# Feature network on one core: three more pairs of tiles change their way of computing, a deeper raw ring and a rearranged tail

## The chip, the cores and the metric

The kernel runs on one core of one Trainium2 chip. The metric is the device time of one execution in microseconds (us). Before the change three executions took 115.75, 115.13 and 115.68 us; their median is 115.68 us.

## What is computed

```python
def _L0_rec_ref(white_features, black_features, side_to_move, W_ft, W1, b1, W2, b2, W3, b3):
    # B = 512, IN = 5120, H = 256; W1 is 32 x 512, W2 32 x 32, W3 1 x 32
    wh = jnp.clip(white_features @ W_ft.T, 0.0, 1.0)
    bh = jnp.clip(black_features @ W_ft.T, 0.0, 1.0)
    x = jnp.concatenate([wh, bh], axis=1)
    x = jax.nn.relu(x @ W1.T + b1)
    x = jax.nn.relu(x @ W2.T + b2)
    evaluation = x @ W3.T + b3
    return evaluation * side_to_move[:, None]
```

All inputs are float32. Nearly all the work is the two products with `W_ft` (5120 deep, 256 wide, for 2 x 512 rows).

## The kernel before

The host lays the weights and both sides' features side by side in `packed`: 5120 rows of 256 + 512 + 512 columns. The depth is cut into 40 tiles of 128 rows, taken as 20 pairs. One raw tile is 640 KB.

**Precision.** TensorE multiplies in float32r. Each operand is therefore split into a high part (rounded, ScalarE, `split_high`) and a low part (what was lost, VectorE, `split_low`), and each product is made from three matmuls: high x high, high x low, low x high. `raw`, `high` and `low` are rings of 8 tiles.

**Three kinds of pair.** The string `PAIRS` gives each of the 20 pairs a letter.

- C: both tiles are multiplied plainly, 12 matmuls of 512 columns each (`tile`, line 453), 24 for the pair. VectorE makes both low parts in one instruction of 2560 columns (line 385).
- S: the pair is taken as a 2 x 2 block product and done in seven products instead of eight (Strassen-Winograd), 21 matmuls (`seven`, line 494). VectorE makes the sums of blocks (`make_sums`, line 315), ScalarE rounds them (`split_sums`), VectorE makes their low parts (line 375). The sums have two buffers. Four of the products (P1, P5, P6, P7) are collected in banks of their own, and the rest goes straight to the four accumulators `acc[0]` to `acc[3]`. The first product, P1, and P2 (which goes to `c11`) need the tiles alone; P5 and P7 need the first part of the sums, P6 and the last two products the second.
- D: as C, but the low part of the features is not made by VectorE: ScalarE writes the negated rounded features to `low` (line 282), and a DMA of GpSimd's queue adds the raw features from memory to it (line 258, `accum_op`, 512 KB). VectorE makes only the low part of the weights (512 columns, line 380). TensorE waits for `raw_added` before such a tile.

Before the change the 20 pairs are `CCCCSCCSDSSDSCDSCSSC`: 8 are S, 3 are D.

**Order of the work.** Every engine walks the pairs in order; ScalarE takes a D pair that follows an S pair ahead of rounding that pair's sums. SP's queue issues the raw loads; tile t waits until the low part of tile t - 8 is made (line 229). ScalarE writes tile t to `high` only when TensorE is done with tile t - 7 at the latest (`tile_used`, line 281). GpSimd's queue issues the accumulating transfers in order, each behind the wait for its negated tile, and behind them the 16 small parameter loads (line 262).

**The tail.** After the 19th pair VectorE combines P1, P5, P6, P7 into four common sums (lines 391 to 396) and takes the accumulator of the last group into the fourth (line 401). Meanwhile TensorE does the last pair group by group, a group being one side and one half of the hidden units (`grouped`, line 541), the last group in two halves of 256 columns into two banks of its own. VectorE adds each group to its common sum (line 408) and clips it to 0..1 (line 413), and TensorE multiplies by `W1` in quarters of the batch (`layer1`, line 552). Layers 2 and 3 and their biases follow.

```python
    dve.wait_ge(tile_used, 2 * LAST)
    dve.wait_ge(shared_made, 3)
    nc.vector.tensor_tensor(shared[:, 3, :], acc[3][:, :], shared[:, 3, :], ALU.subtract)
```

Of the kernel before, what the change touches and what calls it, by code (L numbers as in the profile page):

```python
# [23 lines left out]
ROW = H + SIDES * BATCH  # L24
RING = 8
TURNS = KT // RING
# [11 lines left out]
PAIRS = "CCCCSCCSDSSDSCDSCSSC"  # L38
# [24 lines left out]

PARAMS_AFTER = 2 * RING
# [43 lines left out]
def feature_net_kernel(  # L108
# [16 lines left out]
    assert KT % RING == 0 and RING % 2 == 0 and SEVENS[0] >= RING // 2 and SEVENS[-1] < LAST  # L125
# [5 lines left out]
    with ctx:  # L131
# [17 lines left out]
        clipped = sb("clipped", [P, GROUPS, BATCH])  # L149
        shared = sb("shared", [P, GROUPS, BATCH])  # L150
        u2 = sb("u2", [P, BATCH])
# [25 lines left out]
        raw_loaded = [sem(f"raw_loaded{s}") for s in range(RING)]  # L177
# [11 lines left out]
        shared_made = sem("shared_made")  # L189
        added = sem("added")  # L190
# [4 lines left out]
        clip_done = sem("clip_done")  # L195
        l1_done = sem("l1_done")
# [8 lines left out]
        def loaded(t):  # L205

            turn, s = divmod(t, RING)
            return (turn if s < len(ARRIVALS) else turn + 1) * 16
# [11 lines left out]
        @block.sync  # L220
        def _(sync):
            for s, arrivals in enumerate(ARRIVALS):
                for i, cols in enumerate(arrivals):
                    sync.dma_start(raw[:, s, cols], packed_v[:, s, cols]).then_inc(piece_loaded[s][i], 16)
            for s in range(len(ARRIVALS), RING):
                sync.dma_start(raw[:, s, :], packed_v[:, s, :]).then_inc(raw_loaded[s], 16)
            for t in range(RING, KT):

                sync.wait_ge(low_ready, split_through(t - RING))
                if transferred(t - RING):  # L230

                    sync.wait_ge(negated, transfers_through(t - RING))
                sync.dma_start(raw[:, t % RING, :], packed_v[:, t, :]).then_inc(raw_loaded[t % RING], 16)
# [12 lines left out]
        PARAMS = 16 * len(param_loads)  # L246

        @block.gpsimd
        def _(gpsimd):
            nc.gpsimd.memset(w2_diag[:, :], 0.0).then_inc(consts_set, 1)  # L250
            nc.gpsimd.memset(w3_diag[:, :], 0.0).then_inc(consts_set, 1)
            nc.gpsimd.memset(ones_row[:, :], 1.0).then_inc(consts_set, 1)

            gpsimd.wait_ge(consts_set, 3)
            for t in range(RING, KT):
                if transferred(t):
                    gpsimd.wait_ge(negated, transfers_through(t))
                    gpsimd.dma_start(low[:, t % RING, BOTH], packed_v[:, t, BOTH],  # L258
                                     accum_op=ALU.add).then_inc(raw_added[t % RING], 16)
            gpsimd.wait_ge(tile_used, PARAMS_AFTER)  # L260
            for dst, src in param_loads:
                gpsimd.dma_start(dst, src).then_inc(params_loaded, 16)

        @block.scalar
        def _(act):
            def split_high(s, cols):
                nc.scalar.activation(high[:, s, cols], raw[:, s, cols], ACT.Copy).then_inc(high_ready, 1)  # L267
# [7 lines left out]
            def split_pair(p):  # L275
                for t in (2 * p, 2 * p + 1):
                    s = t % RING
                    act.wait_ge(raw_loaded[s], loaded(t))

                    act.wait_ge(tile_used, t - RING + 1)  # L280
                    if transferred(t):
                        nc.scalar.activation(low[:, s, BOTH], raw[:, s, BOTH], ACT.Copy,  # L282
                                             scale=-1.0).then_inc(negated, 1)
                    split_high(s, columns(t))

            def split_sums(k):
                b = k % SUM_BUFS
                if k >= SUM_BUFS:

                    act.wait_ge(tile_used, 2 * SEVENS[k - SUM_BUFS] + 2)  # L290
                for cols, made in zip(SUM_PARTS, PART_MADE):
                    act.wait_ge(sum_made, k * SUM_STEPS + made)
                    nc.scalar.activation(sums_high[:, b, cols], sums[:, b, cols],  # L293
                                         ACT.Copy).then_inc(sums_high_ready, 1)
# [15 lines left out]
        def _(dve):  # L310
            def split_low(s, cols):
                nc.vector.tensor_tensor(low[:, s, cols], raw[:, s, cols], high[:, s, cols].bitcast(f32),  # L312
                                        ALU.subtract).then_inc(low_ready, 1)

            def make_sums(k):

                b = k % SUM_BUFS
                u = 2 * SEVENS[k] % RING
                v = u + 1

                def step(cols, in0, in1, op):
                    dst = sums[:, b, cols]
                    nc.vector.tensor_tensor(dst, in0, in1, op).then_inc(sum_made, 1)  # L323

                for t in (2 * SEVENS[k], 2 * SEVENS[k] + 1):
                    dve.wait_ge(raw_loaded[t % RING], loaded(t))

                t13 = sums[:, b, 0:2 * BATCH].rearrange("p (i n) -> p i n", i=2)
# [4 lines left out]
                s31 = sums[:, b, S3.start:S1.stop].rearrange("p (i n) -> p i n", i=2)  # L333
# [6 lines left out]
                step(T2, sums[:, b, T3], raw[:, u, WHITE], ALU.add)  # L340

                dve.wait_ge(sum_made, k * SUM_STEPS + 2)
                step(S2, sums[:, b, S1], raw[:, u, UPPER], ALU.add)

                dve.wait_ge(sum_made, k * SUM_STEPS + 3)
                step(T4, raw[:, v, WHITE], sums[:, b, T2], ALU.subtract)

                dve.wait_ge(sum_made, k * SUM_STEPS + 4)
                step(S4, raw[:, v, UPPER], sums[:, b, S2], ALU.add)
# [12 lines left out]
            for p in range(RING // 2, KT // 2):  # L362
                u, v = 2 * p, 2 * p + 1
                su = u % RING
                if PAIRS[p] == "S":
                    k = SEVENS.index(p)
                    b = k % SUM_BUFS
                    make_sums(k)
                    for t in (u, v):
                        dve.wait_ge(high_ready, rounded_through(t))  # L370
                        split_low(t % RING, columns(t))
                    for i, cols in enumerate(SUM_PARTS):

                        dve.wait_ge(sums_high_ready, k * len(SUM_PARTS) + i + 1)
                        nc.vector.tensor_tensor(sums_low[:, b, cols], sums[:, b, cols],  # L375
                                                sums_high[:, b, cols].bitcast(f32),
                                                ALU.subtract).then_inc(sums_low_ready, 1)
                elif PAIRS[p] == "D":
                    dve.wait_ge(high_ready, rounded_through(v))
                    nc.vector.tensor_tensor(low[:, su:su + 2, W_COLS], raw[:, su:su + 2, W_COLS],  # L380
                                            high[:, su:su + 2, W_COLS].bitcast(f32),
                                            ALU.subtract).then_inc(low_ready, 2)
                else:
                    dve.wait_ge(high_ready, rounded_through(v))
                    nc.vector.tensor_tensor(low[:, su:su + 2, :], raw[:, su:su + 2, :],  # L385
                                            high[:, su:su + 2, :].bitcast(f32), ALU.subtract).then_inc(low_ready, 2)


            dve.wait_ge(sevens_done, 1)
# [8 lines left out]

            dve.wait_ge(tile_used, 2 * LAST)
            dve.wait_ge(shared_made, 3)  # L400
            nc.vector.tensor_tensor(shared[:, 3, :], acc[3][:, :], shared[:, 3, :],
                                    ALU.subtract).then_inc(shared_made, 1)

            def add(g, cols, bank, done):

                dve.wait_ge(group_done, done)
                dve.wait_ge(shared_made, GROUPS + 1)
# [3 lines left out]
            def clip(g, cols, done):  # L411
                dve.wait_ge(added, done)
                nc.vector.tensor_scalar(clipped[:, g, cols], clipped[:, g, cols], 0.0, 1.0, ALU.max,
                                        ALU.min).then_inc(clip_done, (cols.stop - cols.start) // QUARTER)
# [3 lines left out]
            for g in range(GROUPS - 2):  # L418
                add(g, whole, acc[g], g + 1)
                clip(g, whole, g + 1)  # L420
            add(GROUPS - 2, whole, acc[GROUPS - 2], GROUPS - 1)
            (first, first_bank), (second, second_bank) = last_halves
# [16 lines left out]
        def _(pe):  # L439
# [54 lines left out]
            def seven(k):  # L494
# [16 lines left out]
                if not stop:  # L511

                    block_product(c11, of_tile(v, UPPER), of_tile(v, WHITE))
# [38 lines left out]
            def layer1(g):  # L552

                for q in range(QUARTERS):

                    pe.wait_ge(clip_done, g * QUARTERS + q + 1)
# [11 lines left out]
            pe.wait_ge(params_loaded, PARAMS)  # L568
# [51 lines left out]
```

## Time and profile before

| | |
|---|---|
| median of 3 executions | 115.68 us (115.13 to 115.75) |
| the profiled execution | 115.40 us |
| its span, first to last instruction | 113.6 us |
| granted TensorE clock | 1.000 of full speed |
| TensorE (PE) busy | 110.4 us, 97% |
| VectorE (DVE) busy | 102.6 us, 90% |
| ScalarE (ACT) busy | 71.2 us, 63% |
| GpSimd (POOL) busy | 14.2 us, 12% |
| raw loads, share of the 16 DMA engines | 58.6% |
| GpSimd's transfers, share of the 16 DMA engines | 15.1% |

The span is what the profile covers; 1.8 us of the measured time lie around it. PE is the matmul, PEld the weight load ahead of each matmul, which overlaps the matmul before it. The end of a matmul is modelled, so the distance from one start to the next is what one costs. The same holds, less strongly, for VectorE and ScalarE: one instruction's recorded end overlaps the next one's start by some 0.1 us.

### The profile page before, as it was taken

The page shows a single profiled execution, that of the slowest core. Times are in us where ns is not written, and L with a number is a line of the kernel's source. Part 1 is how long each engine was busy: PE and PEld are TensorE (multiplying, and loading weights), DVE is VectorE, ACT ScalarE, POOL GpSimd, SP SyncE. Part 2 cuts the span into 40 slices and gives each one's busy share as a digit, 9 for nine tenths or more (in the row PEclk, how much of TensorE's full clock was granted, in tenths as well). Part 3 has the DMA queues.
Part 4 walks back from the last instruction along what each step waited for, and adds up shares of the span by engine and source line. Part 5 has one row for each costly group of instructions (what it writes and reads, how often), then busy time and mean ns, then how long its engine had stood idle before and what let it go on. Part 6 is the DMA issues. An engine that isn't in the chain of part 4 may idle for free.

```text
span 113.6 us, 1422 instructions
## 1 busy us (share of the span) xinstructions
PE 110.4 (97%) x521; PEld 89.5 (79%) x521; DVE 102.6 (90%) x129; ACT 71.2 (63%) x70; POOL 14.2 (12%) x29
## 2 busy tenths in 40 slices
PE   5999999999999999999999999999999999999992
PEld 2688888888888888888888888888888888888860
DVE  0569799899999999999999999999999999989862
ACT  4436787689889924999914999794659079110000
POOL 2000000000005000033000025996000000000000
PEclk9999999999999999999999999999999999999999
DMA  3999999999979999999999998999992000000000
GB/s 85 317 344 422 418 422 416 410 415 418 409 233 407 281 289 283 378 424 417 243 251 394 425 411 178 223 287 404 306 398 83 0 0 0 0 0 6 0 0 1
DMA packets 7438, 29.53 MB, mean 260 GB/s; under 512 B 1264, under 2 KB 1272, under 8 KB 7432
## 3 DMA queue, kind: packets, MB, share of 16 engines
q1 hardware_dynamic: 6056, 26.22, 58.6%
q0 software_dynamic: 1376, 3.23, 15.1%
q8 instruction: 4, 0.07, 0.2%
q14 instruction: 2, 0.02, 0.0%
HBM read 29.45 MB, written 0.00 MB: 259 GB/s over the span
## 4 chain that ended last, share of the span: by engine, by line
PE 97%; DVE 1%; issue 0%
PE acc L449 53%; PE p L492 6%; PE p L491 6%; PE p L490 6%; PE acc L492 5%; PE acc L491 5%; PE acc L490 5%; PE acc L547 4%; PE acc L445 2%; PE p L443 1%; PE p L547 1%; PE p L557 1%; PE p L582 0%; PE p L564 0%; PE p L587 0%
## 5 line engine op out<-in xcount | busy, mean ns | idle before, releaser
L267 ACT ACTIVATE high<-raw 128x1280 fp32r<-128x1280 f32 (+3 forms) x46 | 44.9, 1013 | 10.4 <-DMA raw<-packed 10.4
L312 DVE TENSOR_TENSOR low<-raw,high 128x1280 fp32r<-128x1280 f32 (+3 forms) x34 | 30.8, 940 | 2.7 <-ACT high L267 2.1
L293 ACT ACTIVATE sums_high<-sums 128x1280 fp32r<-128x1280 f32 x16 | 20.2, 1272 | 14.6 <-DVE sums L337 11.8
L449 PE MATMUL acc<-high 128*128 128x512 f32 (+1 forms) x92 | 28.1, 387 | 0.0
L449 PE MATMUL acc<-high,low 128*128 128x512 f32 (+1 forms) x92 | 27.6, 381 | 0.0
L449 PE MATMUL acc<-low,high 128*128 128x512 f32 (+1 forms) x92 | 27.5, 380 | 0.0
L375 DVE TENSOR_TENSOR sums_low<-sums,sums_high 128x1280 fp32r<-128x1280 f32 x16 | 23.1, 1488 | 0.0
L449 PEld LDWEIGHTS acc<-high 128*128 128x128 f32 x92 | 17.1, 190 | 4.1 <-DVE high L357 0.6
L449 PEld LDWEIGHTS acc<-high,low 128*128 128x128 f32 x92 | 17.2, 190 | 3.3
L449 PEld LDWEIGHTS acc<-low,high 128*128 128x128 f32 x92 | 17.0, 188 | 3.3
L385 DVE TENSOR_TENSOR low<-raw,high 128x2560 fp32r<-128x2560 f32 x5 | 14.0, 2821 | 0.0
L258 POOL DMA_DIRECT2D low<-packed x6 | 5.4, 896 | 63.8 <-ACT low L282 63.8
L329 DVE TENSOR_TENSOR sums<-raw 128x1024 f32<-128x1024 f32 x8 | 9.8, 1221 | 0.4 <-DMA raw<-packed 0.4
L490 PE MATMUL p<-sums_high 128*128 128x512 f32 x24 | 9.3, 389 | 0.0
L491 PE MATMUL p<-sums_low,sums_high 128*128 128x512 f32 x24 | 9.3, 389 | 0.0
L492 PE MATMUL p<-sums_high,sums_low 128*128 128x512 f32 x24 | 9.3, 389 | 0.0
L323 DVE TENSOR_TENSOR sums<-raw,sums 128x512 f32<-128x512 f32 (+1 forms) x16 | 7.1, 487 | 0.0
L323 DVE TENSOR_TENSOR sums<-sums,raw 128x512 f32<-128x512 f32 (+1 forms) x16 | 7.1, 487 | 0.0
L282 ACT ACTIVATE low<-raw 128x1024 fp32r<-128x1024 f32 x6 | 6.3, 1046 | 0.3 <-DMA raw<-packed 0.3
L490 PEld LDWEIGHTS p<-sums_high 128*128 128x128 f32 x24 | 4.5, 188 | 0.9
L491 PEld LDWEIGHTS p<-sums_low,sums_high 128*128 128x128 f32 x24 | 4.5, 188 | 0.9
L492 PEld LDWEIGHTS p<-sums_high,sums_low 128*128 128x128 f32 x24 | 4.5, 188 | 0.9
(78 smaller groups left out, 112.2 us busy)
## 6 DMA issues: line engine op xcount, KB each, us to landing
raw<-packed SPq DMA_DIRECT2D x38, 640.0 KB, 9.5
low<-packed POOLq DMA_DIRECT2D x6, 512.0 KB, 9.4
raw<-packed SPq DMA_DIRECT2D x2, 384.0 KB, 4.6
raw<-packed SPq DMA_DIRECT2D x2, 256.0 KB, 3.3
w_sb<-w1t POOLq DMA_DIRECT2D x1, 64.0 KB, 7.7
w_diag<-w2t POOLq DMA_DIRECT2D x4, 4.0 KB, 6.6
w_diag<-w3t POOLq DMA_DIRECT2D x4, 0.1 KB, 6.6
b_col<-b POOLq DMA_DIRECT2D x4, 0.1 KB, 6.7
```

The source lines that it names most:

```text
L267: nc.scalar.activation(high[:, s, cols], raw[:, s, cols], ACT.Copy).then_inc(high_ready, 1)
L282: nc.scalar.activation(low[:, s, BOTH], raw[:, s, BOTH], ACT.Copy, scale=-1.0).then_inc(negated, 1)
L293: nc.scalar.activation(sums_high[:, b, cols], sums[:, b, cols], ACT.Copy).then_inc(sums_high_ready, 1)
L312: nc.vector.tensor_tensor(low[:, s, cols], raw[:, s, cols], high[:, s, cols].bitcast(f32), ALU.subtract).then_inc(low_ready, 1)
L323: nc.vector.tensor_tensor(dst, in0, in1, op).then_inc(sum_made, 1)
L329: nc.vector.tensor_tensor(t13, raw[:, u:u + 2, BLACK], raw[:, u, BOTH].rearrange("p (i n) -> p i n", i=2), ALU.subtract).then_inc(sum_made, 1)
L375: nc.vector.tensor_tensor(sums_low[:, b, cols], sums[:, b, cols], sums_high[:, b, cols].bitcast(f32), ALU.subtract).then_inc(sums_low_read ...
L385: nc.vector.tensor_tensor(low[:, su:su + 2, :], raw[:, su:su + 2, :], high[:, su:su + 2, :].bitcast(f32), ALU.subtract).then_inc(low_ready, 2)
L449: return nc.tensor.matmul(acc[side * HB + hb][:, cols], w[:, s, hb * P:(hb + 1) * P], x[:, s, start + cols.start:start + cols.stop], start ...
L490: nc.tensor.matmul(to[:, :], w_high, x_high, start=first, stop=False)
L491: nc.tensor.matmul(to[:, :], w_high, x_low, start=False, stop=False)
L492: return nc.tensor.matmul(to[:, :], w_low, x_high, start=False, stop=stop)
```

## The change

- `PAIRS` becomes `CCCCSCCSDSSDSSDSDSSD`: pair 13 goes from C to S, pairs 16 and 19 from C to D. That is 9 S pairs and 5 D pairs.
- `raw` becomes a ring of 12 tiles; `high` and `low` stay at 8. The first 12 raw loads wait for nothing.
- `sums` has one buffer. Before the sums of each S pair but the first, VectorE waits until the low parts of the last S pair's sums are made. `clipped` and `u2` use its memory in the tail, `shared` that of raw slots.
- At the first S pair VectorE splits its first tile ahead of the sums.
- In the last S pair P2 stands ahead of the sums' products, as in the others.
- GpSimd's queue issues four parameter loads behind each of the first four D pairs; TensorE waits for them only ahead of layer 1.
- In the tail TensorE opens the half bank of the last half group with a matmul of zeros (256 columns); VectorE writes the accumulator's half less the common sum into that bank, TensorE adds the last half group on top, and VectorE clips straight from the bank, without an add. The first half keeps its add.
- GpSimd clips block 0.

```diff
@@ -35,7 +36,7 @@
-PAIRS = "CCCCSCCSDSSDSCDSCSSC"
+PAIRS = "CCCCSCCSDSSDSSDSDSSD"
...
@@ -138,17 +139,20 @@
-        raw_flat = sb("raw", [P, RING * ROW])
-        raw = raw_flat[:, :].rearrange("p (s n) -> p s n", s=RING)
+        raw_flat = sb("raw", [P, RAW_RING * ROW])
+        raw = raw_flat[:, :].rearrange("p (s n) -> p s n", s=RAW_RING)
         high = sb("high", [P, RING, ROW], f32r)
         low = sb("low", [P, RING, ROW], f32r)
-        sums = sb("sums", [P, SUM_BUFS, SUMS])
+        sums = sb("sums", [P, SUMS])
...
@@ -222,15 +228,16 @@
-            for s in range(len(ARRIVALS), RING):
+            for s in range(len(ARRIVALS), RAW_RING):
                 sync.dma_start(raw[:, s, :], packed_v[:, s, :]).then_inc(raw_loaded[s], 16)
...
+            for t in range(RAW_RING, KT):
+
+                first_sums = t - RAW_RING == 2 * SEVENS[0]
+                sync.wait_ge(low_ready, split_through(t - RAW_RING + first_sums))
+                if transferred(t - RAW_RING):
+
+                    sync.wait_ge(negated, transfers_through(t - RAW_RING))
+                sync.dma_start(raw[:, t % RAW_RING, :], packed_v[:, t, :]).then_inc(raw_loaded[t % RAW_RING], 16)
...
@@ -252,19 +260,28 @@
             for t in range(RING, KT):
                 if transferred(t):
                     gpsimd.wait_ge(negated, transfers_through(t))
                     gpsimd.dma_start(low[:, t % RING, BOTH], packed_v[:, t, BOTH],
                                      accum_op=ALU.add).then_inc(raw_added[t % RING], 16)
-            gpsimd.wait_ge(tile_used, PARAMS_AFTER)
-            for dst, src in param_loads:
-                gpsimd.dma_start(dst, src).then_inc(params_loaded, 16)
+
+                    if t % 2 == 1:
+                        for dst, src in param_loads[behind:behind + PARAMS_AT_ONCE]:
+                            gpsimd.dma_start(dst, src).then_inc(params_loaded, 16)
+                        behind += PARAMS_AT_ONCE
+
+
+            gpsimd.wait_ge(added, 1)
+            nc.gpsimd.tensor_scalar(clipped[:, 0, :], clipped[:, 0, :], 0.0, 1.0, ALU.max,
+                                    ALU.min).then_inc(first_clip_done, 1)
...
@@ -308,45 +324,48 @@
+                if k > 0:
+
+                    dve.wait_ge(sums_low_ready, k * len(SUM_PARTS))
...
@@ -361,31 +380,38 @@
+                    if k == 0:
+
+                        dve.wait_ge(high_ready, rounded_through(u))
+                        split_low(u, columns(u))
                     make_sums(k)
-                    for t in (u, v):
+                    for t in (u, v)[k == 0:]:
                         dve.wait_ge(high_ready, rounded_through(t))
...
@@ -396,35 +422,40 @@
-            nc.vector.tensor_tensor(shared[:, 3, :], acc[3][:, :], shared[:, 3, :],
+            nc.vector.tensor_tensor(shared[:, 3, first], acc[3][:, first], shared[:, 3, first],
                                     ALU.subtract).then_inc(shared_made, 1)
+            dve.wait_ge(bank_opened, 1)
+            nc.vector.tensor_tensor(second_bank[:, second], acc[3][:, second], shared[:, 3, second],
+                                    ALU.subtract).then_inc(shared_made, 1)
...
+            add(0, whole, acc[0], 1)
+            add(1, whole, acc[1], 2)
+            dve.wait_ge(added, 2)
+            clip(1, whole, clipped[:, 1, :])
+            add(2, whole, acc[2], 3)
             add(GROUPS - 1, first, first_bank, GROUPS)
-            clip(GROUPS - 2, whole, GROUPS - 1)
-            add(GROUPS - 1, second, second_bank, GROUPS + 1)
-            clip(GROUPS - 1, first, GROUPS)
-            clip(GROUPS - 1, second, GROUPS + 1)
+            dve.wait_ge(added, GROUPS - 1)
+            clip(GROUPS - 2, whole, clipped[:, GROUPS - 2, :])
+            dve.wait_ge(added, GROUPS)
+            clip(GROUPS - 1, first, clipped[:, GROUPS - 1, first])
+            dve.wait_ge(group_done, GROUPS + 1)
+            clip(GROUPS - 1, second, second_bank[:, second])
...
@@ -508,9 +539,8 @@
-                if not stop:
-
-                    block_product(c11, of_tile(v, UPPER), of_tile(v, WHITE))
+
+                block_product(c11, of_tile(v, UPPER), of_tile(v, WHITE))
...
@@ -520,8 +550,6 @@
                 if stop:
                     last.then_inc(sevens_done, 1)
-
-                    block_product(c11, of_tile(v, UPPER), of_tile(v, WHITE))
...
@@ -565,13 +596,21 @@
             pe.wait_ge(low_ready, split_through(KT - 1))
-            pe.wait_ge(params_loaded, PARAMS)
+            for t in (KT - 2, KT - 1):
+                if transferred(t):
+                    pe.wait_ge(raw_added[t % RING], added_through(t))
+
+            (first, first_bank), (second, second_bank) = last_halves
+            pe.wait_ge(shared_made, 1)
+            nc.tensor.matmul(second_bank[:, second], zeros[:, 0:P], zeros[:, second],
+                             start=True, stop=False).then_inc(bank_opened, 1)
             for g in range(GROUPS - 1):
                 grouped(g, acc[g]).then_inc(group_done, 1)
 
-            pe.wait_ge(shared_made, GROUPS + 1)
-            for cols, bank in last_halves:
-                grouped(GROUPS - 1, bank, cols, first=True).then_inc(group_done, 1)
+            pe.wait_ge(shared_made, GROUPS + 2)
+            grouped(GROUPS - 1, first_bank, first, first=True).then_inc(group_done, 1)
+            grouped(GROUPS - 1, second_bank, second).then_inc(group_done, 1)
+            pe.wait_ge(params_loaded, PARAMS)
             for g in range(GROUPS):
                 last = layer1(g)
```

## Rows read from the trace of the kernel before

**Rows 1.** The page, busy time of each engine.

```profile
PE 110.4 (97%) x521; PEld 89.5 (79%) x521; DVE 102.6 (90%) x129; ACT 71.2 (63%) x70; POOL 14.2 (12%) x29
```

**Rows 2.** The chain of waits, in order of time: start us, us, what.

```profile
103.14 4.08 PE acc L547 x18
107.22 1.43 PE p L547 x12
```

**Rows 3.** Timeline of the weight loads, pairs 12 and 18: start us, us, engine, line.

```profile
67.40 0.19 PEld L490 LDWEIGHTS p<-high 128*128 128x128 f32 x1
...
68.76 0.19 PEld L490 LDWEIGHTS p<-sums_high 128*128 128x128 f32 x1
...
98.00 0.19 PEld L490 LDWEIGHTS p<-high 128*128 128x128 f32 x1
```

**Rows 4.** Timeline of VectorE: pair 4's sums, pairs 11 to 13, pair 19.

```profile
20.53 1.23 DVE L329 TENSOR_TENSOR sums<-raw 128x1024 f32<-128x1024 f32 x1 [0.43 <-DMA raw<-packed]
...
58.70 0.69 DVE L380 TENSOR_TENSOR low<-raw,high 128x512 fp32r<-128x512 f32 x1
59.30 1.22 DVE L329 TENSOR_TENSOR sums<-raw 128x1024 f32<-128x1024 f32 x1
...
64.51 2.89 DVE L375 TENSOR_TENSOR sums_low<-sums,sums_high 128x1280 fp32r<-128x1280 f32 x2
67.32 2.82 DVE L385 TENSOR_TENSOR low<-raw,high 128x2560 fp32r<-128x2560 f32 x1
...
97.83 2.82 DVE L385 TENSOR_TENSOR low<-raw,high 128x2560 fp32r<-128x2560 f32 x1
```

**Rows 5.** Timeline of ScalarE: tile 8, then tiles 26 to 28.

```profile
18.87 0.74 ACT L267 ACTIVATE high<-raw 128x640 fp32r<-128x640 f32 x1 [0.30 <-DMA raw<-packed]
...
63.67 2.43 ACT L267 ACTIVATE high<-raw 128x1280 fp32r<-128x1280 f32 x2
66.00 1.05 ACT L282 ACTIVATE low<-raw 128x1024 fp32r<-128x1024 f32 x1
```

**Rows 6.** GpSimd's transfers: line 258's times to landing; packets at 57:58; 39:40; two issues.

```profile
DMA to landing us min/median/max: 7.6/9.4/11.9
...
q0 software_dynamic: 53, 0.21, 104.8%
...
q0 software_dynamic: 32, 0.13, 65.4%
q1 hardware_dynamic: 32, 0.16, 42.2%
...
33.83 1.05 POOL L258 DMA_DIRECT2D low<-packed  x1 [32.71 <-ACT low L282]
35.63 0.89 POOL L258 DMA_DIRECT2D low<-packed  x1 [0.75 <-ACT low L282]
```

**Rows 7.** Timeline of the tail: VectorE, TensorE's last loads of layer 1; GpSimd's clear.

```profile
101.14 0.69 DVE L391 TENSOR_TENSOR u<-p,shared 128x512 f32<-128x512 f32 x1 [0.49 <-PE p L492]
101.87 0.69 DVE L393 TENSOR_TENSOR shared<-u,p 128x512 f32<-128x512 f32 x1
102.47 0.68 DVE L394 TENSOR_TENSOR shared<-p,u 128x512 f32<-128x512 f32 x1
...
104.54 0.69 DVE L408 TENSOR_TENSOR clipped<-acc,shared 128x512 f32<-128x512 f32 x1 [0.19 <-PE acc L547]
...
108.31 0.42 DVE L413 TENSOR_SCALAR clipped<-clipped 128x512 f32<-128x512 f32 x1
108.69 0.42 DVE L408 TENSOR_TENSOR clipped<-p,shared 128x256 f32<-128x256 f32 x1
109.03 0.48 DVE L413 TENSOR_SCALAR clipped<-clipped 128x256 f32<-128x256 f32 x2
...
109.37 0.34 PEld L557 LDWEIGHTS p<-clipped,w_sb 128*32 128x32 f32 x8 [0.19 <-DVE clipped L413]
...
0.74 0.21 POOL L250 MEMSET w_diag<- 128x128 f32 x1 [0.29 <-POOLq L611]
```

More of the change, by code:

```diff
@@ L148, in feature_net_kernel @@
         zeros = sb("zeros", [P, BATCH], bf16)
-        clipped = sb("clipped", [P, GROUPS, BATCH])
-        shared = sb("shared", [P, GROUPS, BATCH])
-        u2 = sb("u2", [P, BATCH])
+        clipped = sums[:, 0:GROUPS * BATCH].rearrange("p (g n) -> p g n", g=GROUPS)
+        u2 = sums[:, GROUPS * BATCH:SUMS]
+        spare = (KT - RAW_RING) % RAW_RING * ROW
+        shared = raw_flat[:, spare:spare + GROUPS * BATCH].rearrange("p (g n) -> p g n", g=GROUPS)
         w1_sb = sb("w1_sb", [P, GROUPS, L])
@@ L176, in feature_net_kernel @@
         piece_loaded = [[sem(f"piece_loaded{t}_{i}") for i in range(len(a))] for t, a in enumerate(ARRIVALS)]
-        raw_loaded = [sem(f"raw_loaded{s}") for s in range(RING)]
+        raw_loaded = [sem(f"raw_loaded{s}") for s in range(RAW_RING)]
         high_ready = sem("high_ready")
@@ L246, in feature_net_kernel @@
         PARAMS = 16 * len(param_loads)
+        assert PARAMS_AT_ONCE * PAIRS.count("D") >= len(param_loads)
         @block.gpsimd
@@ L254, in _ @@
             gpsimd.wait_ge(consts_set, 3)
+            behind = 0
             for t in range(RING, KT):
@@ L331, in make_sums @@
                                         ALU.subtract).then_inc(sum_made, 1)
-                s31 = sums[:, b, S3.start:S1.stop].rearrange("p (i n) -> p i n", i=2)
+                s31 = sums[:, S3.start:S1.stop].rearrange("p (i n) -> p i n", i=2)
                 at = u * ROW + UPPER.start
@@ L379, in _ @@
                     dve.wait_ge(high_ready, rounded_through(v))
-                    nc.vector.tensor_tensor(low[:, su:su + 2, W_COLS], raw[:, su:su + 2, W_COLS],
+                    nc.vector.tensor_tensor(low[:, su:su + 2, W_COLS], raw[:, ru:ru + 2, W_COLS],
                                             high[:, su:su + 2, W_COLS].bitcast(f32),
@@ L406, in add, with clip @@
                 dve.wait_ge(group_done, done)
-                dve.wait_ge(shared_made, GROUPS + 1)
+                dve.wait_ge(shared_made, GROUPS + 2 if g == GROUPS - 1 else GROUPS)
                 nc.vector.tensor_tensor(clipped[:, g, cols], bank[:, cols], shared[:, g, cols],
                                         ALU.add).then_inc(added, 1)
-            def clip(g, cols, done):
-                dve.wait_ge(added, done)
-                nc.vector.tensor_scalar(clipped[:, g, cols], clipped[:, g, cols], 0.0, 1.0, ALU.max,
+            def clip(g, cols, taken):
+                nc.vector.tensor_scalar(clipped[:, g, cols], taken, 0.0, 1.0, ALU.max,
                                         ALU.min).then_inc(clip_done, (cols.stop - cols.start) // QUARTER)
             whole = slice(0, BATCH)
[L418 to L422, printed above, removed]
-            add(GROUPS - 1, first, first_bank, GROUPS)
-            clip(GROUPS - 2, whole, GROUPS - 1)
-            add(GROUPS - 1, second, second_bank, GROUPS + 1)
-            clip(GROUPS - 1, first, GROUPS)
-            clip(GROUPS - 1, second, GROUPS + 1)
+            add(0, whole, acc[0], 1)
[3 more added lines that the diff above has]
+            add(2, whole, acc[2], 3)
+            add(GROUPS - 1, first, first_bank, GROUPS)
+            dve.wait_ge(added, GROUPS - 1)
[4 more added lines that the diff above has]
+            clip(GROUPS - 1, second, second_bank[:, second])
             dve.wait_ge(l1_done, 1)
@@ L554, in layer1 @@
                 for q in range(QUARTERS):
-                    pe.wait_ge(clip_done, g * QUARTERS + q + 1)
+                    if g == 0:
+                        pe.wait_ge(first_clip_done, 1)
+                    else:
+                        pe.wait_ge(clip_done, (g - 1) * QUARTERS + q + 1)
                     last = nc.tensor.matmul(l1_ps[parts(q), 0:QUARTER], w1_sb[:, g, :],
```

63 lines of the change are left out of this document (32 added, 31 removed).

## The prediction

> **What bounds the kernel now.** I read the busy totals first, then the chain of waits, then TensorE's weight loads against VectorE's timeline, and last the transfers. TensorE is busy 97% of the span, VectorE 90% [rows 1]. The chain is one unbroken row of TensorE from 8.3 us on. In it 18 matmuls of 512 columns take 4.08 us, 0.227 us each, and 12 of 256 columns 1.43 us, 0.119 us each [rows 2]. No row of TensorE waits between 8.3 and 108.6 us. So today every matmul removed is worth its full 0.227 us, and what must be asked is whether the other engines still deliver in time afterwards. (I give times of TensorE by the start of the weight load, and name pairs of tiles by their place 0 to 19 in `PAIRS`.)
>
> **Fewer matmuls.** A pair by classical products has 24 matmuls, a pair in seven products 21. Pair 13 goes from C to S: 3 x 0.227 = 0.68 us off the path. Pairs 16 and 19 go from C to D, still 24 each.
>
> **VectorE's work.** It is in one unbroken row from 20.53 to 97.83 + 2.82 = 100.65 us [rows 4], so its lateness is a plain sum. From the start of the sums of an S pair to the next pair it takes 67.32 - 59.30 = 8.02 us; the first part of the low sums is ready 6.70 us after the start (64.51 + 1.49), the second 8.10 us after it; a D pair takes 59.30 - 58.70 = 0.60 us [rows 4]. Changes:
> - The low split of tile 8 (0.74 us of the row) runs while VectorE waits 0.43 us for tile 9 [rows 4]; its high part is there at 18.87 + 0.74 = 19.6 us [rows 5]. I take 0.5 us gained from there on.
> - `sums` has one buffer now, so an S pair directly behind an S pair waits for the instruction just before it. What such a wait costs is seen in the last stage: the instruction that waits for `u2` starts 101.87 - 101.14 = 0.73 us after it, the next without such a wait 0.60 us after [rows 7]: 0.13 us each, at pairs 10, 13 and 18. Behind a D pair the 0.60 us instruction hides it. The Trainium skill ("VectorE: DVE Perf Modes", The DRAIN you can't avoid) says that between Vector instructions "the semaphore costs nothing extra here"; by that the 0.39 us would be nothing, and the waits below shorter by as much. The row decides for me.
> - Pair 13 costs 8.02.
>
> So the sums of pair 13 begin at 67.32 - 0.50 + 2 x 0.13 = 67.08, their first low part is ready at 73.78. TensorE wants it six matmuls into the pair (68.76 - 67.40 = 1.36 us [rows 3]); the pair begins at 67.40 + 21 x 0.227 = 72.16, so at 73.52. VectorE is 0.26 us late, with 0.06 us to be seen (its clip ends at 109.31, the load it releases starts at 109.37 [rows 7]) 0.32, and the second part is 0.04 us later still: **0.36 us of wait**. Pairs 14 to 17 relieve it. Pair 18's sums begin at 67.08 + 3 x 8.02 + 2 x 0.60 + 0.13 = 92.47, the second low part is seen at 100.63. TensorE, which before began this pair at 98.00 [rows 3], would without waits want it at 98.00 - 0.68 + 12 x 0.227 = 100.04. So the waits of both pairs come to **0.59 us in all**, nearly the whole 0.68. Without the three matmuls moved ahead of the sums of the last S pair it would be 0.68 us more there; as a move it costs nothing itself, covered by the 9 matmuls that now stand before P6.
>
> **ScalarE.** It works ahead: after the sums of an S pair (63.67) it takes about 4.2 us for a D pair [rows 5]. At pair 13 it has both tiles of pair 14 done at about 69.3 and the second high sums at 71.6, where VectorE asks for them at 67.08 + 6.6 = 73.7: hidden by 2 us, and late in earnest only if that cover goes. The ring of 12 brings raw tiles earlier; the 0.28 us that VectorE waited there before is lost in nothing now.
>
> **Transfers.** Ten accumulating ones instead of six. Alone they move 0.21 MB in a microsecond, beside the raw tiles 0.13, packet for packet (32 against 32) [rows 6]: 2.5 or 4.2 us of the engines for each 0.52 MB. The deeper ring queues more raw tiles, and as the packets alternate this doesn't push the accumulating ones back further than for tiles 16 and 17, both beside raw loads. There the second was issued at 35.63, 1.8 us behind the first, and landed 11.9 us later, 13.7 us after the first one's issue [rows 6]. Tile 28's was negated at 66.00 + 1.05 [rows 5] and issued 0.3 us later; now about 0.9 us sooner, at 66.4, since the sums ahead come 0.4 us sooner and ScalarE rounds only half of tile 26. So tile 29 lands at about 80.1; TensorE wants it 33 matmuls after the start of pair 13 and the wait there: 72.16 + 33 x 0.227 + 0.36 = 80.0. That 0.2 us would come out of the wait at pair 18, so it adds nothing. Tiles 32 and 33 follow (issued about 74.8 and 76.9, landed 88.5, wanted 90.2). Tiles 38 and 39: VectorE's sums of pair 17 begin at 84.32, ScalarE is through with them 4.4 us later, two splits and the two negated copies put the issues at 91.8 and 93.9. The raw tiles are all in by then (about 90), so both go alone: 5.0 us of data, landed 100.5 to 102. The tail wants them at 102.67: cover 0.7 us at least. The parameter loads, four behind each of the first four D pairs, are 16 as before and wanted only at 108.6. SP's queue: no wait of it decides, raw tiles 38 and 39 are issued by 72.3.
>
> **The tail.** P6's last matmul releases the common sums; between it and the tail lay 9 matmuls, now 6 (1.36 us). `u2` began 0.42 us after the start of that matmul (98.00 + 12 x 0.227 = 100.72; 101.14 [rows 7]) and took 0.69. It now begins at 101.73, so the opening matmul, wanted at 102.67, is released 0.2 us ahead. It has 256 columns: +0.12 us; bounds 0 and 0.23 (one of 512). VectorE's four common sums and two halves end at about 101.73 + 0.73 + 3 x 0.60 + 0.34 + 0.42 = 105.0; the add of group 0 is held by 0.46 us, hidden, since the add of group 1 can't come before 104.54 + 1.36 = 105.9 [rows 7]. The write of half a bank to PSUM has no row; I take the 0.42 of a read of it, bounds 0.3 and 0.7, covered until group 3's first half needs it, about 107. GpSimd's clip: the only rows near are its clears, 0.21 us for 128 columns [rows 7], so 0.2 to 0.9 us, against 2.9 us of cover (105.7 to 108.6). At the end VectorE ran clip, add, clip, clip: 108.31 to 109.52 [rows 7], and the last 8 weight loads of layer 1 stood 0.19 us behind it. Now the second half is clipped straight from its bank: start 108.86, with 0.42 us for PSUM ended 109.28: **-0.24 us**, bounds 0 and -0.30.
>
> **Sum.** -0.68 + 0.59 + 0.12 - 0.24 = -0.21 us. The profiled execution took 115.40 us, 0.28 below the median of the runs (115.68, from 115.13 to 115.75): 115.19, so 115.2. A measurement of this kernel tells 0.5% (0.58 us) from no change, hardly less.
>
> **Rivals.**
> 1. *VectorE keeps pace*: the exposed wait is nothing, or TensorE's own start is a little later. For it: the sum misses by only 0.3 us at each of two places, in 80 us of added durations. Then -0.80: 114.6. Against: VectorE had no idle time to give in those 80 us.
> 2. *The last transfers come late* (slower). Pair 19 by transfers puts a landing right ahead of the tail, where before there was a 2.82 us instruction of VectorE that ended 2.1 us early. It decides from 8.8 us between the issue of tile 39's and its landing. The six before took 7.6 to 11.9, median 9.4 [rows 6]; all had raw loads beside them, which speaks against it. With 9.4 the tail waits 0.7 us, with 11.9 3.2; the middle, 10.6, gives +1.9: 117.1. A landing of 80.1 for tile 29 that comes 1 us later is the small form of it (+0.8).
> 3. *The new steps of the tail cost instead of pay* (opening matmul late behind `u2`, GpSimd or PSUM write slow): the 0.24 isn't gained and 0.4 lost: 115.8.
> 4. *The change does less than it says*: VectorE is still behind by more, as each of the 9 S pairs pays the exposed wait (6 x 0.13 more): 116.0.
>
> **How the numbers follow.** Forecast 0.43, rivals 0.29, 0.16, 0.07, 0.05. The forecast's own range is 114.8 to 115.7, of which a quarter lies below 115.1. Faster by over 0.5%: 0.29 + 0.10 = 0.39; slower (above 116.26): most of rival 2 and a little of 4, 0.16; within: 0.45. The range runs from 114.4, rival 1 with the scatter of a run, to 116.4, which takes in rivals 3, 4 and the small forms of 2, and leaves out its large ones.
>
> **What would show it.** 518 + 1 matmuls. TensorE's rows: waits on VectorE's low sums of 0.3 to 0.4 us at pair 13 and 0.2 at pair 18, none else. VectorE: 0.73 us steps at S behind S, low split of tile 8 ahead of the first sums. The last accumulating transfer landed before 102.6. Last clip about 0.25 us sooner behind the last group. Wrong, if TensorE has no waits (then 114.6), or if it waits on a transfer, for over 0.3 us.

## The result and the profile after

The changed kernel takes 115.24 us (median of 22 executions, 114.68 to 115.68); the kernel before, measured beside it, 115.62 us (22 executions, 115.13 to 116.04). The ratio is 0.9961, 95% interval 0.9947 to 0.9974: 0.45 us faster, less than 0.5%, but clear of no change. The profiled execution took 115.27 us. The page of the changed kernel, busy totals, DMA bandwidth in 40 slices, queues:

```profile
span 113.4 us, 1440 instructions
PE 110.2 (97%) x519; PEld 89.8 (79%) x519; DVE 103.1 (91%) x137; ACT 76.2 (67%) x76; POOL 19.9 (18%) x34
...
GB/s 84 312 368 406 421 422 419 410 417 415 410 417 415 365 278 288 354 410 414 281 291 301 417 421 412 278 291 311 321 264 151 11 7 166 194 3 6 0 0 1
...
q1 hardware_dynamic: 6056, 26.22, 58.2%
q0 software_dynamic: 1952, 5.33, 24.3%
```

Two matmul records fewer than in [rows 1] are three removed and the opening one added. The accumulating transfers' new last pair stands alone in the second hill of the GB/s row. VectorE's timeline, the rows that answer to [rows 4] (first sums; pairs 9 and 10; pairs 12 to 14; pair 18):

```profile
20.86 1.22 DVE L348 TENSOR_TENSOR sums<-raw 128x1024 f32<-128x1024 f32 x1
...
42.24 1.21 DVE L348 TENSOR_TENSOR sums<-raw 128x1024 f32<-128x1024 f32 x1
...
50.37 1.23 DVE L348 TENSOR_TENSOR sums<-raw 128x1024 f32<-128x1024 f32 x1
...
67.14 1.23 DVE L348 TENSOR_TENSOR sums<-raw 128x1024 f32<-128x1024 f32 x1
...
92.53 1.22 DVE L348 TENSOR_TENSOR sums<-raw 128x1024 f32<-128x1024 f32 x1
...
97.75 2.88 DVE L398 TENSOR_TENSOR sums_low<-sums,sums_high 128x1280 fp32r<-128x1280 f32 x2
```

Pair 13's sums start at 67.14 (forecast 67.08), pair 18's at 92.53 (92.47). From the sums of an S pair to those of an S pair right behind it takes 50.37 - 42.24 = 8.13 us in place of 8.02. The early split of tile 8 moved VectorE by 0.41 us (the second S pair's sums start at 33.62, before at 34.03), where I had taken 0.5.

TensorE's weight loads, the first of pair 4, the first of pair 13's sums, and around pair 18's sums:

```profile
27.19 0.19 PEld L521 LDWEIGHTS p<-high 128*128 128x128 f32 x1
...
74.11 0.19 PEld L521 LDWEIGHTS p<-sums_high 128*128 128x128 f32 x1
...
99.04 0.19 PEld L523 LDWEIGHTS acc<-high,low 128*128 128x128 f32 x1
99.29 0.19 PEld L521 LDWEIGHTS p<-sums_high 128*128 128x128 f32 x1
...
100.42 0.19 PEld L523 LDWEIGHTS p<-sums_high,sums_low 128*128 128x128 f32 x1
100.69 0.19 PEld L521 LDWEIGHTS p<-sums_high 128*128 128x128 f32 x1
```

Here the waits that I forecast are nearly missing: none at pair 13, and at pair 18 the steps are 0.25 and 0.27 us in place of 0.227, some 0.07 us together. The reason stands in the first row: pair 4 begins at 27.19. In the kernel before it began at 26.60. TensorE's instructions are the same in both until then. The difference begins with the first real matmuls. Timeline of TensorE in the changed kernel:

```profile
5.04 0.63 PE L480 MATMUL acc<-low,high 128*128 128x256 f32 x2
5.47 0.63 PE L480 MATMUL acc<-high 128*128 128x256 f32 x2
...
6.32 0.63 PE L480 MATMUL acc<-low,high 128*128 128x256 f32 x2
...
8.27 0.40 PE L480 MATMUL acc<-high 128*128 128x256 f32 x2
8.50 0.40 PE L480 MATMUL acc<-high,low 128*128 128x256 f32 x2
```

Two matmuls of 256 columns take 0.43 us here until 6.75 us, which is 1.2 GHz (512 columns in 0.43 us), and 0.23 us from 8.27 on, the level of 2.4 GHz. In the trace of the kernel before the slow steps end soon after 4.65. TensorE had been busy since 1.2 us in both. The clock column of the profile reads 1.00 in each of these windows; but the trace's own record of the full clock begins at 7.07 us of the span here and at 4.80 in the kernel before, where the steps change. So TensorE's row starts 0.6 us later in this one execution, just as late as VectorE's row would have made it: the waits were hidden by that.

The tail: the opening matmul, GpSimd's clip, VectorE's last clips, the first matmuls of layer 1 and the bias behind them.

```profile
102.93 0.28 PE L605 MATMUL p<-zeros 128*128 128x256 bf16 x1
102.97 0.48 PE L575 MATMUL acc<-high 128*128 128x512 f32 x1
103.28 0.40 PE L575 MATMUL acc<-low,high 128*128 128x512 f32 x1
...
105.90 1.92 POOL L277 TENSOR_SCALAR sums<-sums 128x512 f32<-128x512 f32 x1 [11.01 <-DVE sums L438]
...
108.40 0.62 DVE L442 TENSOR_SCALAR sums<-sums 128x512 f32<-128x512 f32 x2
...
108.67 1.15 PE L588 MATMUL p<-sums,w_sb 128*32 128x128 f32 x32
108.93 0.42 DVE L442 TENSOR_SCALAR sums<-p 128x256 f32<-128x256 f32 x1
...
109.75 0.48 PE L595 MATMUL p<-ones_row,b_row 1*128 1x128 f32 x2
```

The second matmul of the first group comes at 103.28, where without the opening it would be at 102.93 + 0.23 = 103.16: 0.12 us. From layer 1's start to the bias it is 1.08 us; in the kernel before's timeline it was 109.92 - 108.58 = 1.34: the last clip gives 0.26 us.

### The profile page after: what moved, and what is told of

It reads as the page before. It is cut to its first block, busy times and chain, and to the rows that moved or that the text cites. A ratio compares the mean times of both kernels' runs of the same rounds, so it can differ in the third digit from the quotient of the medians.

```text
span 113.4 us, 1440 instructions
## 1 busy us (share of the span) xinstructions
PE 110.2 (97%) x519; PEld 89.8 (79%) x519; DVE 103.1 (91%) x137; ACT 76.2 (67%) x76; POOL 19.9 (18%) x34
## 4 chain that ended last, share of the span: by engine, by line
PE 97%; DVE 1%; issue 0%
PE acc L480 49%; PE p L522 7%; PE p L523 7%; PE p L521 7%; PE acc L523 5%; PE acc L522 5%; PE acc L521 5%; PE acc L575 4%; PE acc L476 2%; PE p L474 1%; PE p L575 1%; PE p L588 1%; PE p L621 0%; PE p L595 0%; PE p L626 0%
## 5 line engine op out<-in xcount | busy, mean ns | idle before, releaser
L329 DVE TENSOR_TENSOR low<-raw,high 128x1280 fp32r<-128x1280 f32 (+3 forms) x36 | 32.9, 948 | 2.7 <-ACT high L283 2.1
L309 ACT ACTIVATE sums_high<-sums 128x1280 fp32r<-128x1280 f32 x18 | 22.4, 1268 | 12.4 <-DVE sums L356 11.3
L398 DVE TENSOR_TENSOR sums_low<-sums,sums_high 128x1280 fp32r<-128x1280 f32 x18 | 25.9, 1481 | 0.0
L480 PE MATMUL acc<-high 128*128 128x512 f32 (+1 forms) x84 | 25.8, 389 | 0.0
L480 PE MATMUL acc<-high,low 128*128 128x512 f32 (+1 forms) x84 | 25.5, 385 | 0.0
L480 PE MATMUL acc<-low,high 128*128 128x512 f32 (+1 forms) x84 | 25.4, 385 | 0.0
L267 POOL DMA_DIRECT2D low<-packed x10 | 9.1, 907 | 76.3 <-ACT low L298 76.3
L480 PEld LDWEIGHTS acc<-high,low 128*128 128x128 f32 x84 | 16.0, 195 | 3.0
L298 ACT ACTIVATE low<-raw 128x1024 fp32r<-128x1024 f32 x10 | 10.5, 1046 | 0.3 <-DMA raw<-packed 0.3
L408 DVE TENSOR_TENSOR low<-raw,high 128x2560 fp32r<-128x2560 f32 x2 | 5.6, 2815 | 0.0
```

The lines of the kernel that those rows point to most:

```text
L298: nc.scalar.activation(low[:, t % RING, BOTH], raw[:, t % RAW_RING, BOTH], ACT.Copy, scale=-1.0).then_inc(negated, 1)
L309: nc.scalar.activation(sums_high[:, b, cols], sums[:, cols], ACT.Copy).then_inc(sums_high_ready, 1)
L329: nc.vector.tensor_tensor(low[:, s, cols], raw[:, t % RAW_RING, cols], high[:, s, cols].bitcast(f32), ALU.subtract).then_inc(low_ready, 1)
L398: nc.vector.tensor_tensor(sums_low[:, b, cols], sums[:, cols], sums_high[:, b, cols].bitcast(f32), ALU.subtract).then_inc(sums_low_ready, 1)
L480: return nc.tensor.matmul(acc[side * HB + hb][:, cols], w[:, s, hb * P:(hb + 1) * P], x[:, s, start + cols.start:start + cols.stop], start ...
```

## The experiments

Each is an edit of the changed kernel, except where it says of the kernel before. Ratios are to the kernel before, measured on the same chip, with their 95% intervals. They compare all executions and aren't quotients of the medians, and the runs are spread over three chips, on which the kernel before took 115.42 to 115.65 us; so where a difference of medians and one of ratios disagree, both are given. Theory V: VectorE's row sets when the tail can start. Rival T: TensorE's own row does, and VectorE has slack.

**1. One VectorE instruction more.**

```diff
+                    if k == len(SEVENS) - 1:
+                        nc.vector.tensor_copy(extra_sb[:, :], zeros[:, :])
                     make_sums(k)
```

> The changed kernel with one more VectorE instruction of 512 columns (about 0.35 us, its result isn't used) ahead of the sums of pair 18. Theory V (VectorE's unbroken row sets when the tail can start): the low sums of pair 18 come 0.35 us later, TensorE waits 0.3 to 0.4 us more there, and the time rises by 0.3 us or more, to about 115.55. Rival T (TensorE's own row sets it, and VectorE has slack): no change, 115.24.

115.14 us, 0.9961 (0.9942 to 0.9981): no change to be seen. The trace says why the dose was too small: the instruction also fills the wait of S behind S, so VectorE lost 0.22 us, not 0.35 (sums of pair 17 to 18: 8.35 us for 8.13). In the same trace TensorE's pair 4 began early, at 26.39, and it did stand: 0.35 us in all around P5 of pair 18. Theory V's 115.55 was missed with the 0.35; 0.22 us is too little to decide between the theories by time.

**2. Four of them** (raw ring of 10 for room, so the run to compare with is run 6).

> The changed kernel with a raw ring of 10 (which alone measured the same, 115.24) and four more VectorE instructions of 512 columns ahead of the sums of pair 18, each into memory of its own; their results aren't used. One such instruction cost VectorE 0.22 us net, four should cost 0.22 + 3 x 0.33 = 1.2 us. Theory V (VectorE's row sets the start of the tail): nearly all of it arrives, 116.4 against 115.24, and TensorE waits about 1.2 us more ahead of P5 of pair 18. Rival T (VectorE has slack there): 115.9 or less.

116.28 us, 1.0067 (1.0045 to 1.0089): 1.04 us more than run 6 by the medians, 1.06 by the ratios (1.2 by the ratios against the changed kernel). Timeline of TensorE:

```profile
99.17 0.50 PE L525 MATMUL acc<-high 128*128 128x512 f32 x1 [0.36 <-DVE low L330]
...
99.73 0.40 PE L527 MATMUL acc<-high,low 128*128 128x512 f32 x1
100.57 0.50 PE L525 MATMUL p<-sums_high 128*128 128x512 f32 x1 [0.44 <-DVE sums_low L402]
100.91 0.39 PE L526 MATMUL p<-sums_low,sums_high 128*128 128x512 f32 x1
```

VectorE lost 1.23 us, and about 1.05 of it arrived. The wait shows in two places: ahead of P2, for the low part of the pair's second tile (99.17, 0.53 us late), and ahead of P5 (100.57, 0.61 us late). V holds; with T's slack of 0.5 us it would have been 115.9.

**3. Two buffers for the sums, without the wait.**

```diff
-RAW_RING = 12
+RAW_RING = 10
-        sums = sb("sums", [P, SUMS])
+        sums_flat = sb("sums", [P, SUM_BUFS * SUMS])
...
-                if k > 0:
-
-                    dve.wait_ge(sums_low_ready, k * len(SUM_PARTS))
```

> The changed kernel with two buffers for the sums again (raw ring of 10 to make room), so that VectorE doesn't wait for its own last instruction at S behind S. If that wait costs 0.13 us three times, VectorE is 0.39 us earlier at pair 18; by the page that says such a wait is free, not at all. Theory V: TensorE's waits at pairs 13 and 18 go, the time falls by 0.1 to 0.4 us, by how late TensorE's own row is; about 115.0. Rival T: no change.

114.66 us (6 executions), 0.9916 (0.9893 to 0.9938): 0.52 to 0.58 us faster than the changed kernel, more than the 0.1 to 0.4 expected.

**4. The same again, beside run 6 on one chip.**

> The kernel with two sums buffers and a raw ring of 10 once more, on this chip, beside the ring of 10 alone: 114.7, ratio 0.991 to 0.994. Theory V: faster than the ring of 10 alone by 0.2 to 0.4 us, VectorE's sums of pair 18 start 0.38 us earlier against its first sums. Rival T: the same as the ring of 10 alone.

114.97 us (6 executions), 0.9941 (0.9918 to 0.9964), against 115.24 and 0.9975 with the ring of 10 alone: 0.27 us by the medians, 0.39 by the ratios. VectorE's timeline:

```profile
42.36 1.21 DVE L347 TENSOR_TENSOR sums<-raw 128x1024 f32<-128x1024 f32 x1
...
50.38 1.21 DVE L347 TENSOR_TENSOR sums<-raw 128x1024 f32<-128x1024 f32 x1
```

S behind S takes 8.02 us again, and TensorE's timeline has no wait at pairs 13 and 18. So the wait for its own last instruction costs VectorE 0.11 us each time, and two buffers give it back. By the Trainium skill ("VectorE: DVE Perf Modes", The DRAIN you can't avoid) it would have been free; these traces don't agree. This version beats both kernels.

**5. Pair 13 by classical products.** `PAIRS = "CCCCSCCSDSSDSCDSDSSD"`

> The changed kernel with pair 13 by classical products again (8 S, 5 D): three matmuls more, VectorE 5.3 us less. Theory V: TensorE then has no waits at all, and what returns is 0.68 us less the waits that go (0.07 in the profiled execution, 0.6 by the prediction): +0.1 to +0.6, about 115.6. Rival (TensorE alone always sets the time): the full 0.68, 115.92.

115.39 us, 0.9989 (0.9970 to 1.0008). Three matmuls more cost 0.15 to 0.3 us in place of 0.68; the rest, 0.4 to 0.5, fits the waits that go, since TensorE waits nowhere for VectorE in this trace. The profiled execution (116.19 us, one of the slowest of 12) shows something else, tile 29's transfer:

```profile
81.30 0.70 PE L480 MATMUL acc<-high 128*128 128x512 f32 x2 [0.78 <-DMA low<-packed]
```

It was issued at 68.88 and landed 12.3 us later, at 81.2, the packets of the raw loads beside it. That is the small form of my second rival, seen in one execution; in the changed kernel's trace the same transfer took 10.8 us.

**6. Raw ring of 10 alone.** `RAW_RING = 10`

> The changed kernel with a raw ring of 10, and nothing else. The run with two sums buffers had a ring of 10 as well and gained 0.58 us at 115.24 to 114.66, more than the 0.38 us that VectorE's row moved. If the buffers did it all, this run stays at 115.24. If the shorter queue of raw loads ahead of the accumulating transfers had a share, this one gains 0.2 us: 115.05.

115.24 us, 0.9975 (0.9960 to 0.9991): between 12 and 10 tiles the ring's length has no share that can be seen. Its trace shows the waits at their largest, since pair 4 began at 26.24. TensorE's timeline at pairs 13 and 18:

```profile
73.15 0.39 PE L523 MATMUL acc<-high,low 128*128 128x512 f32 x1
73.63 0.50 PE L521 MATMUL p<-sums_high 128*128 128x512 f32 x1
73.97 0.40 PE L522 MATMUL p<-sums_low,sums_high 128*128 128x512 f32 x1
...
98.73 0.39 PE L523 MATMUL acc<-high,low 128*128 128x512 f32 x1
99.02 0.50 PE L521 MATMUL p<-sums_high 128*128 128x512 f32 x1
99.36 0.40 PE L522 MATMUL p<-sums_low,sums_high 128*128 128x512 f32 x1
```

0.48 and 0.34 where 0.227 would be: 0.36 us at pair 13; 0.29 and 0.34: 0.18 us at pair 18. That is 0.54 in all, for 0.59 forecast. But TensorE started 0.36 us earlier here than the forecast took it (26.60) and VectorE's sums of pair 18 only 0.21 earlier (92.26 for 92.47), so by the forecast's own working the waits should have been 0.15 us more, 0.74. Counted over TensorE's whole row (table below), with the small delays that a single step doesn't show, they come to 0.67.

**7. The last half group as before.** One VectorE instruction for the fourth common sum, no opening matmul, and an add ahead of the last clip.

> The changed kernel with the last half group as before: no opening matmul, one VectorE instruction for the whole of the fourth common sum, and an add ahead of the last clip; GpSimd still clips block 0. In the trace of the changed kernel the opening matmul moved the next matmul's start by 0.27 to 0.30 us in place of 0.23, 0.05 us, and stood 0.2 us behind the load before it; the last clip gained 0.25. Mine: the tail starts 0.1 to 0.2 us sooner, layer 1 ends 0.24 us later behind it: +0.05 us, within noise. Rival (the seeding is worth its whole 0.24): 115.5.

115.38 us, 0.9981 (0.9964 to 0.9998): 0.14 to 0.23 us slower. The seeding (the opening matmul with the common sum written into its bank) is worth what the prediction had (0.24 less 0.12), within the error of either; my expectation of 0.05 had counted the opening too dear, from the load's start. The edit isn't quite the old tail: the last add stands behind the clip of the first half, right ahead of the clip that waits for it, and layer 1 takes 109.87 - 108.39 = 1.48 us to the bias, where the kernel before took 1.34; so up to 0.14 us of the loss may be this order. The trace also has the waits that the changed kernel's lacks: pair 4 began at 26.58, and TensorE lost 0.27 us at pair 13 and some 0.2 at pair 18.

**8. Block 0 clipped by VectorE.**

> The changed kernel with block 0 clipped by VectorE, straight after its add. GpSimd's clip took 1.92 us, 105.90 to 107.82, and was wanted at 108.66. VectorE's clip takes 0.43 us, behind an add that ends at 105.80; the add of group 1 at 105.98 then waits until about 106.3, with the add of group 2 at 107.34 still on time: no change, 115.24. Rival (VectorE is full in the tail): 0.3 us slower, 115.55.

115.20 us, 0.9966 (0.9946 to 0.9985): no change. VectorE has the room, and GpSimd's clip buys nothing.

**9. P2 of the last S pair behind P6.**

> The changed kernel with P2 of the last S pair behind P6 again. The three matmuls (0.68 us) then no longer stand ahead of the sums' products, while VectorE's low sums come no sooner. The prediction: 0.68 us more wait at pair 18, 115.9. Rival: P2 behind P6 gives the common sums 0.68 us more ahead of the tail, and TensorE has that much to spare: no change, 115.24.

115.86 us, 1.0021 (1.0000 to 1.0042): 0.62 us slower by the medians, 0.69 by the ratios.

```profile
98.54 0.39 PE L523 MATMUL p<-high,low 128*128 128x512 f32 x1
99.59 0.47 PE L521 MATMUL p<-sums_high 128*128 128x512 f32 x1 [0.66 <-DVE sums_low L398]
```

TensorE stands for VectorE's sums until 99.59, 0.82 us late. P2 ahead is needed for the rest to pay.

**10. The kernel before with the new pairs alone.**

> The kernel before with the new string of pairs and nothing else (ring of 8, two sums buffers, P2 behind in the last S pair, tail as before; TensorE also waits for the last two transfers). VectorE has no exposed waits (0.39 less) but no early split (0.5 more), and P2 behind takes 0.68 us of cover at pair 18. VectorE's second low part of pair 18 is then seen at 100.73; TensorE, without c11 ahead, wants it at 99.36: 1.4 us of wait, -0.68 for the matmuls: about 116.3. Rival (the ring of 8 lets raw tiles come late as well): later than 116.6. Rival T: 115.0.

117.28 us, 1.0149 (1.0123 to 1.0175), 1 us more than expected. The wait at pair 18 is there, 0.8 us where 1.4 was expected, another 0.4 us at pair 13, and one that I hadn't seen coming, ahead of the tail:

```profile
103.55 0.39 PE L492 MATMUL acc<-high,sums_low 128*128 128x512 f32 x1
104.81 0.47 PE L547 MATMUL acc<-high 128*128 128x512 f32 x1 [0.88 <-DMA b_col<-b]
```

TensorE waits 1.03 us for a parameter load. All 16 of them had been issued behind tile 39's transfer, from 94.86 on, and the wait for them stood ahead of the tail.

**11. The same with the parameter loads four behind each of the first four D pairs.**

> The kernel before with the new pairs, which took 117.28 us, and in addition the parameter loads four at a time behind each of the first four D pairs. In the trace without this TensorE stood 1.03 us ahead of the tail for a parameter load that had been issued behind tile 39's transfer. If that wait is the parameters' alone, 116.3; if it only hides tile 39's transfer or the common sums, 117.0 or more.

115.92 us, 1.0041 (1.0013 to 1.0069), 0.4 us below the 116.3 expected, and the wait ahead of the tail is gone. So moving the parameter loads is worth 1.2 to 1.4 us as soon as pair 19 comes by transfers. I had listed this move as costing nothing, and not asked what it saves.

With the parameter loads moved, the new pairs alone still lose: the interval lies above 1. By the ratios the changed kernel is 0.92 us below this run. An estimate from the runs: P2 ahead 0.62 to 0.69, the early split 0.41 (seen on VectorE only; no run takes it out alone), the seeding 0.14 to 0.23, less 0.27 to 0.39 for the single buffer of sums, make 0.8 to 1.1.

**What ties them together.** The time from the start of pair 18's sums on VectorE to the opening matmul, and TensorE's time from pair 4 to it, in the traces with P2 ahead, pair 13 in seven products and the opening matmul:

| kernel | pair 4 begins on TensorE | sums of pair 18 | opening matmul | from the sums | from pair 4 |
|---|---|---|---|---|---|
| the changed kernel | 27.19 | 92.53 | 102.93 | 10.40 | 75.74 |
| one instruction more | 26.39 | 92.38 | 102.70 | 10.32 | 76.31 |
| four more | 26.82 | 93.81 | 104.13 | 10.32 | 77.31 |
| raw ring of 10 | 26.24 | 92.26 | 102.61 | 10.35 | 76.37 |
| block 0 by VectorE | 27.21 | 92.77 | 103.13 | 10.36 | 75.92 |
| two buffers (run 3) | 26.71 | 92.15 | 102.51 | 10.36 | 75.80 |
| two buffers (run 4) | 26.89 | 92.30 | 102.62 | 10.32 | 75.73 |

Without waits TensorE needs 75.7 us from pair 4: in the kernel before it is 102.98 - 26.60 = 76.38, less 0.68. TensorE's start differs by 0.97 us, the time from VectorE's sums by 0.08. With one buffer VectorE's row sets the tail wherever TensorE started early; in the changed kernel's own profiled execution TensorE started so late that both rows arrive together. With two buffers they do so in both traces: there is little more to gain from VectorE alone.

## Why the prediction was right

- **The mechanism.** Three matmuls less, 0.68 us, of which VectorE's lateness takes a large part: right, and shown by runs 2, 3, 4 and 9. VectorE's two starts were met to 0.06 us in the profiled execution (among the traces with one buffer and no added instruction its sums of pair 18 start anywhere from 92.26 to 92.77, so this closeness is partly luck); the exposed wait was 0.11 us for 0.13.
- **The term that was mis-sized** is the wait of 0.59 us. Counted as TensorE's time from pair 4 to the tail over 75.7 us, the waits were 0.0 in the changed kernel's trace, 0.2 in run 8's, 0.5 in run 7's and 0.7 in run 6's: about 0.35 on the mean. The distance between the two rows was right within 0.11 us: by the working the opening matmul comes 10.43 us after the sums of pair 18 (102.67 + 0.23 - 92.47), in the traces 10.32 to 10.40. What failed is the start: the working took TensorE's row to be the old one, less three matmuls, with the start of one profiled execution. That start isn't fixed: in the 13 traces pair 4 begins between 26.24 and 27.21. In the profiled execution of the changed kernel the late start took the place of the waits, so the trace had none of those I had named as the sign; by my own last sentence the forecast would have been wrong there, and the time of 114.6 that I had bound to "no waits" didn't come, because TensorE's later start took what the waits gave. The second half of rival 1's condition (TensorE's own start a little later) was met there, but not its time.
- **The time of 115.2 is partly luck.** The forecast was 0.21 us less than the profiled execution's 115.40, which was itself 0.22 below the median of 22 (115.62); from the median known then, 115.68, the same sum would have given 115.47. The measured change is 0.38 us by the medians and 0.45 by the ratio, about twice the forecast. With waits of 0.35 in place of 0.59, and the tail as measured, the same sum gives -0.68 + 0.35 + 0.12 - 0.26 = -0.47.
- **The tail.** Opening matmul 0.12 us, as forecast; the last clip -0.26 for -0.24. GpSimd's clip took 1.92 us where I had bounded it by 0.2 to 0.9 from a clear of 128 columns: wrong by more than twice at the upper bound, and hidden all the same, with 0.84 us left to layer 1's first load (107.82 to 108.66). The write of half a bank to PSUM took 0.42 us, as taken.
- **Transfers.** Tile 29 landed at 79.4 (80.1 forecast), tiles 38 and 39 were issued at 91.90 and 94.02 (91.8 and 93.9) and landed after 5.4 and 6.3 us, at 97.3 and 100.3, sooner than the 100.5 to 102 that I allowed. (The working gave 4.2 us of data to a transfer beside raw loads; 0.52 MB at 0.13 MB in a microsecond are 4.0, and nothing hangs on it.) Rival 2 didn't come true; only its small form was seen, once, in run 5. What I had left out is the parameter loads: without their move pair 19 by transfers would have cost 1 us ahead of the tail.
- **Cover.** P2 ahead: 0.68 forecast, 0.62 to 0.69 found.

What stays open is why TensorE's row starts where it does. Two things are seen to move it. The record of the full clock begins anywhere from 4.19 to 7.07 us of the span in the 13 traces, and the three in which it comes after 6.8 us have the three latest starts of pair 4 (27.17 to 27.21). And TensorE can stand at 8 us for a raw tile: in run 9's trace, with the full clock from 4.83 us on, it waits until 8.62 for ScalarE, which had waited 2.10 us for its load until 8.15, and pair 4 begins at 26.93.

```profile
8.62 0.51 PE L480 MATMUL acc<-high 128*128 128x256 f32 x2 [0.40 <-ACT high L283]
```

The length of the raw ring isn't it: with 12 tiles pair 4 begins from 26.39 to 27.21, with 10 from 26.24 to 26.89, with 8 from 26.60 to 27.17. VectorE's first sums start anywhere from 20.47 to 21.09, so its row isn't fixed either, and the scatter of the two kernels is much the same (0.91 and 1.00 us).

## What to carry to other kernels

When the bounding engine has no wait anywhere, work out how far behind it the next engine is at each place before taking work away: here 0.68 us was there to be had, and 0 to 0.7 of it, by the execution, lay behind VectorE's row. Removing a wait of VectorE for its own last instruction (a second buffer) was then worth 0.3 to 0.6 us, about as much as the whole change. Take the start of each row from several executions, and not from one: the size of a wait between two rows is the difference of two starts, and here each scatters by more than the wait. And what is queued behind a transfer that is moved late, here 16 tiny loads, is moved with it.

## What the runs showed of the hardware

- Behind a stop of TensorE, even one of 0.1 us, the step from the first matmul to the second is 0.30 to 0.34 us instead of 0.227 (run 6: 73.63 to 73.97 and 99.02 to 99.36; run 2: 100.57 to 100.91; run 9: 99.59 to 99.90): each stop costs 0.08 to 0.11 us more than the wait itself.
- A clip (max, then min) of 512 float32 columns took GpSimd 1.92 us and VectorE 0.43.
- A VectorE instruction of 512 float32 columns that waits for the one just before it starts 0.73 us after that one's start, without such a wait 0.60; at S behind S it is 0.11 us each time.
- An accumulating transfer of 512 KB landed 5.4 to 6.3 us after its issue with no raw loads beside it, and after 8.8 to 12.1 us with them, in the changed kernel's trace; over all traces the last pair of transfers took 5.4 to 6.5 us and the others 6.4 to 14.5.
- TensorE is busy from 1.2 us on in every execution, and leaves 1.2 GHz anywhere from 4.19 to 7.07 us: 2.9 us apart.
